# A fifth TensorE lookup column in every fourth batch, and histogram digits made inside the batch loop

### Which function is being tuned?

```python
h = (x_flat @ W_gat).reshape(M, HEADS, NUM_EXPERTS)          # M = 16384, 4 heads x 4
src = jnp.concatenate([edge_index[0], loops])
dst = jnp.concatenate([edge_index[1], loops])
a_src = (h * att_src).sum(-1)
a_dst = (h * att_dst).sum(-1)
e = leaky_relu(a_src[src] + a_dst[dst], 0.2)
e_max = segment_max(e, dst, M)
ee = exp(e - e_max[dst])
denom = segment_sum(ee, dst, M)
alpha = ee / (denom[dst] + 1e-16)
agg = segment_sum(h[src] * alpha[:, :, None], dst, M).reshape(M, 16) + b_gat
scores = layernorm(agg).reshape(M, HEADS, NUM_EXPERTS).mean(1)
# top 2 of 4 experts, softmax weights g; out = sum over experts of g * (gelu(x @ W1 + b1) @ W2 + b2)
```

### What does the change do?

The fourth batch of each round has a fifth lookup column on TensorE and one gather less on GpSimd. The digits of the destinations, made before for all 2048 edges of a lane in four passes ahead of the loop, are made for the first round ahead of it and for each next round at the end of the one before, by three operations over 64 edges of a lane. To make room, the attention's `xn2`, `x_sq` and `rest` change places in `shared` with `edge_dst`, whose words the digits overwrite as they are made, and `digit_i` gets a small buffer of its own.

```diff
-    OWN, OWNS, L1, L2 = 5, (5, 5, 5, 4), 8, 16
+    OWN, OWNS, L1, L2 = 5, (5, 5, 5, 5), 8, 16
...
-        xn2 = shared[:, 4096:4608].rearrange("p (r t d) -> p r t d", r=2, d=D)
-        x_sq = shared[:, 4608:4864].rearrange("p (t d) -> p t d", d=D)
+        xn2 = shared[:, 6144:6656].rearrange("p (r t d) -> p r t d", r=2, d=D)
+        x_sq = shared[:, 6656:6912].rearrange("p (t d) -> p t d", d=D)
         hot = shared[:, 0:2 * HUNIT * P].bitcast(BF16).rearrange("p (s u n b) -> p s u n b", s=2, u=HUNIT, b=2)
         digit = shared[:, 4096:6144].bitcast(BF16).rearrange("p (a h b) -> p a h b", h=2, b=2)
-        edge_dst = shared[:, 6144:8192].bitcast(I32)
-        digit_i = work[:, 0:EB].bitcast(I32)
+        edge_dst = shared[:, 4096:6144].bitcast(I32)
+        digit_i = sb("digit_i", [P, 32, 2, 2], I32)
...
-        rest = shared[:, 4096:6144].rearrange("p (n h e) -> p n h e", h=HD, e=EX)
+        rest = shared[:, 6144:8192].rearrange("p (n h e) -> p n h e", h=HD, e=EX)
...
             dve.wait_ge(piece_ready, PIECES)
-            pre.step(V.tensor_scalar(digit_i, edge_dst, 7, None, ALU.logical_shift_right))
-            pre.mark(V.tensor_copy(digit[:, :, 0, :], digit_i.rearrange("p (a b) -> p a b", b=2)))
-            pre.step(V.tensor_scalar(edge_dst, edge_dst, P - 1, None, ALU.bitwise_and))
-            pre.step(V.tensor_copy(digit[:, :, 1, :], edge_dst.rearrange("p (a b) -> p a b", b=2)))
+            def split_digits(chain, j):
+
+                dst = edge_dst[:, bass.ds(j * 64, 64)].rearrange("p (a b) -> p a b", b=2)
+                chain.mark(V.tensor_scalar(digit_i[:, :, 0, :], dst, 7, None, ALU.logical_shift_right))
+                chain.step(V.tensor_scalar(digit_i[:, :, 1, :], dst, P - 1, None, ALU.bitwise_and))
+                chain.step(V.tensor_copy(digit[:, bass.ds(j * 32, 32), :, :], digit_i[:, :, :, :]))
+
+            split_digits(pre, 0)
...
                         if s == 1 and not (final and g == 3):
                             expert_sums(j, h)
+                            if h == 1:
+                                split_digits(st, j + 1)
                         dve.wait_ge(run_ready, n + 1)
...
-                st.turn(j, 4 * 17)
+                st.turn(j, 4 * 17 + 3)
```

### What did one profiled run look like?

The page is one execution under the profiler, slowest core; times in us unless marked ns, Lnnn a source line. Parts: engine busy times, 40 slices in busy tenths (PEclk is TensorE's granted clock), DMA queues, the critical chain, the costliest instruction groups (busy, mean ns, idle before and its releaser), DMA issues. The chain is left out here.

```text
span 2770.0 us, 54112 instructions
## 1 busy us (share of the span) xinstructions
PE 2242.9 (81%) x19729; PEld 1939.2 (70%) x19729; DVE 2343.2 (85%) x5633; ACT 973.9 (35%) x1951; POOL 1838.7 (66%) x1863
## 2 busy tenths in 40 slices
PE   0777776179999999999999999999999999999000
PEld 0556665168888888888888888888888888887000
DVE  9999999978888888888888888887888888888577
ACT  3566656423232322232323222232323222232255
POOL 2533331177777777777777777777777777777674
PEclk9767767589999999999999999999999999999555
DMA  5111110212222222222222222222222222221343
GB/s 131 37 27 29 30 27 18 77 44 63 52 55 59 60 52 55 59 60 52 55 56 59 55 52 55 60 60 52 55 54 60 57 52 55 60 59 37 113 123 97
DMA packets 185661, 160.00 MB, mean 58 GB/s; under 512 B 87200, under 2 KB 164432, under 8 KB 184048
## 3 DMA queue, kind: packets, MB, share of 16 engines
q1 hardware_dynamic: 109600, 115.98, 13.9%
q0 software_dynamic: 58464, 36.86, 9.1%
q10 hardware_dynamic: 17408, 4.35, 0.7%
HBM read 100.61 MB, written 56.43 MB: 57 GB/s over the span
## 5 line engine op out<-in xcount | busy, mean ns | idle before, releaser
L709 POOL DMA_INDIRECT key_b<-node_table,src_i x1568 | 1539.0, 982 | 477.8 <-issue 477.8
L837 PE MATMUL ps_sort<-piece,work 128*128 128x256 bf16 x12288 | 1406.9, 273 | 20.7 <-DVE work L1297 20.7
L837 PEld LDWEIGHTS ps_sort<-piece,work 128*128 128x128 bf16 x12288 | 1190.0, 98 | 195.8 <-issue 63.3
L1025 ACT ACTIVATE ex<-expo 128x136 f32<-128x136 f32 x128 | 40.5, 316 | 1248.9 <-DVE expo L1391 1237.0
L687 POOL DMA_INDIRECT shared<-vocabulary_rows,ids x128 | 154.8, 1209 | 267.6 <-ACT X L955 194.8
L1348 DVE TENSOR_TENSOR shared<-iota,shared 128x1024 bf16<-128x1024 bf16 x512 | 319.7, 681 | 0.0
L837 PE MATMUL ps_att<-piece,work 128*128 128x256 bf16 x2304 | 267.0, 273 | 0.0
L1314 DVE TENSOR_TENSOR shared<-ps_sort,low_mask 128x512 f32<-128x512 f32 x256 | 164.8, 686 | 115.0 <-PE ps_att L837 89.0
L1297 DVE TENSOR_SCALAR work<-near_code 128x640 bf16<-128x640 bf16 (+1 forms) x1024 | 256.9, 322 | 0.0
L837 PEld LDWEIGHTS ps_att<-piece,work 128*128 128x128 bf16 x2304 | 224.0, 98 | 25.5
L1145 DVE TENSOR_TENSOR key_b<-key_a 128x1024 f32<-128x1024 f32 (+1 forms) x176 | 192.2, 1136 | 1.6
(11 more groups left out here) (262 smaller groups left out, 2585.6 us busy)
## 6 DMA issues: line engine op xcount, KB each, us to landing
spare<-row_codes SPq DMA_DIRECT2D x96, 320.0 KB
slot_rows<-orow SPq DMA_DIRECT2D x128, 204.0 KB, 2.0
key_b<-node_table,src_i POOLq DMA_INDIRECT x1568
expert_rows<-y_out SPq DMA_DIRECT2D x64, 256.0 KB
big<-expert_rows SPq DMA_DIRECT2D x8, 2048.0 KB, 7.9
spare<-row_codes SPq DMA_DIRECT2D x32, 256.0 KB
result<-shared ACTq DMA_DIRECT2D x7, 512.0 KB, 9.6
vocabulary_rows<-big SPq DMA_DIRECT2D x2, 1360.0 KB
```

The source lines that it names most:

```text
L709: pool.indirect_dma_start(grow[:, i % GROW, c, :], None, table, bass.IndirectOffsetOnAxis(ap=gidx[:, i * CH + c:i * CH + c + 1], axis=0)). ...
L837: m = pe.matmul(ps_own[s][:, c, :] if c < 4 else ps_fifth[s], onehot[:, s, l, c * P:(c + 1) * P], piece[:, k, l, :, :].rearrange("p f l -> ...
```

### What were the times without the change?

| | us |
|---|---|
| median of 3 runs (range) | 2774.71 (2772.19 to 2778.45) |
| the profiled execution, its own time | 2771.75 |
| its span | 2770.0 |
| VectorE (DVE) busy | 2343.2 (85%) |
| TensorE (PE) busy | 2242.9 (81%) |
| GpSimd (POOL) busy | 1838.7 (66%) |
| ScalarE (ACT) busy | 973.9 (35%) |
| L709, node row gathers on GpSimd, x1568 | 1539.0 busy, 477.8 between them |
| L837, lookup matmuls into `ps_sort` and `ps_att`, x14592 | 1406.9 and 267.0 busy |

### Did it help?

The kernel needs nearly the same time, 0.48% more.

| | median us | runs | ratio to before (95% interval) |
|---|---|---|---|
| before, beside it | 2771.8 | 8 | |
| changed | 2785.31 (2783.15 to 2788.46) | 8 | 1.0048 (1.0039 to 1.0057) |

The change makes the kernel slower by 13.5 us; forecast were 18.5 us and 2793 us. The forecast's time rests on the 2774.7 us of the first three runs of the kernel before, 2.9 us above the median of eight. The profiled execution took 2786.36 us over a span of 2784.6 us.

The account below looks back on a forecast made before the run. The prediction took TensorE as the bound all through the loop: first lookup at 581.5 us, 31.75 rounds of 62.7 us and 6.7 us of VectorE work reach 2579 us, 18.5 us slower in sum, so 2793 us, range 2782 to 2810.

Parts of the forecast that it names:

- TensorE becomes the bound of the loop: All through the batch loop, the twentieth column fills TensorE's 1.31 us of idle time, making rounds at least 62.6, likely 62.7 us.
- GpSimd as the bound of the kernel before: From 1000 to 2500 us, 49 gathers of 1.278 us set a round of 62.6 us; 48 would take 61.3 us.
- The start: Ahead of the loop, digit passes shrink to about 0.7 us, bringing the first lookup 4.3 us forward to 581.5 us.
- The size: At the last batch's prefix: 581.5 us, 31.75 rounds of 62.7 us and 6.7 us give 2579 us, against 2560.4 before.
- the warning: In the batch with the digits, VectorE comes within half a microsecond of TensorE's pace; some 1.6 us a round are added.
- The faster rival: In the loop, GpSimd stays the bound; 32 gathers of 1.278 us go, 41 us, giving 2734 us; chance of faster 0.09.

### Why the prediction came out right, and what in it was off

**The main cause.** Adding TensorE's twentieth lookup column to a round of four batches costs more than leaving out the gather that it replaces gives back. Without that gather and with nothing in its place the kernel took 2747.7 us, 23.7 us below the kernel before. With the column added to that (and the wider VectorE operations that go with it) it took 2781.3 us, 33.6 us more, and with the digits moved into the loop as well 2785.3 us, another 4.0 us. These are steps between four kernels, so that their sum, 13.9 us, must agree with the measured 13.5 us but for the two medians of the kernel before, 2771.4 and 2771.8 us. That the column's price is TensorE's and not VectorE's is shown by the changed kernel with 23 of the added column's 24 matmuls left out: 2747.8 us, 37.5 us less, with VectorE's work as it was.

**TensorE becomes the bound of the loop: right.** The prediction filled TensorE's idle time of an early round with the added column and got 62.6 us as the least for a round, 62.7 us as likely. Measured were rounds of 62.6 us with the whole change, where TensorE was busy 99.9% of the time from 1250 to 2500 us, and of 62.4 us with the column alone, where it was busy without a gap. GpSimd had finished its gathers 42.7 us before the last batch needed them. This is the step that carried the forecast. A column takes 2.62 us, 109 ns for each of 24 matmuls of 256 columns. The Trainium skill, page "TensorE: Matmul & The Clock Gate", section "Back-to-back issue gap", gives the gap of isolated matmuls at the full clock as columns / 2.4 + 2.5 ns, which makes 109.2 ns here: the trace, a stream of weight loads and matmuls, agrees.

**GpSimd as the bound of the kernel before: right for the end, not for the pace of the first third.** The prediction took GpSimd's 62.6 us a round, from 1000 to 2500 us, as the pace. In fact batches went by at 61.3 us a round until 1204 us, with one wait for gathers of 0.27 us, and at 62.4 us after that. GpSimd begins at 542.4 us, and its gathers of the first batch were ready 27.3 us before they were needed. At 63.7 us a round against 61.3 us that lead was down to 3.0 us after ten rounds. Since GpSimd gathers without a gap to 2558.9 us, its chain sets the end all the same: with the digits in the loop and no added column, the early rounds took 61.8 us, and the last batch came at 2558.7 us against 2560.4 us. Batch by batch, the changed kernel loses about 1.4 us in each of the first ten rounds (it is 3.4 us ahead at the first batch and 10.3 us behind at batch 40) and about 0.25 us in each later one, to 16.0 us at the last batch. The forecast did not need this split, because it took the end before from a row and built the end after from TensorE's rounds; a reader who had scaled the late pace alone would have expected almost no loss.

**The start: right, a little too large.** Digits for one round only were to bring the first lookup 4.3 us forward. The digits did shrink by 4.3 us. ScalarE's work that VectorE waits for ahead of them ended 0.6 us later in that execution, and the first batch stood 3.4 us earlier.

**The size: one term a little too large.** The prediction's sum was a first lookup at 581.5 us, 31.75 rounds of 62.7 us and 6.7 us behind them, 2579 us in all. Measured were 582.4 us, 31.75 rounds of 62.6 us (3.3 us less in all) and 6.7 us: 2576.5 us. Another 1.5 us are in the stretch after the loop, 208.1 us against 209.6 us in the two profiled executions, which the prediction took as unchanged. They lie in one place: GpSimd's idle time ahead of the first gather of that stretch is 4.06 us before and 2.23 us in the changed kernel. It is 4.04 us in the other kernel with 1568 gathers and 2.21 to 2.23 us in all that have 1536; why is open. So of the 23.7 us that leaving out the gather gave, 21.9 us came in the loop.

**The digits in the loop: the warning was right, and small.** The prediction said that VectorE would come within half a microsecond of TensorE's pace in the batch with the digits. It went past it: the digits took 1.34 us, 0.66 us of it idle time at the turn of the loop, while the histogram's one-hots, which VectorE makes behind them, were ready only 0.96 us before TensorE needed them. TensorE's weight loads then waited 0.35 us a round, and rounds grew by 0.25 us. Put one batch earlier, where VectorE waited 1.9 us for its next lookup, the digits cost nothing that shows: 2776.7 us against 2785.7 us for the changed kernel on the same chip, 9.0 us less. So the digits belong to the loss with 4.0 us where they stand, the 3.4 us of the earlier start already taken off. With them moved, the kernel is still slower than before, by a ratio of 1.0020 (1.0011 to 1.0029).

**The faster rival (2734 us): out.** It priced 32 gathers at 1.278 us each, 41 us. Leaving them out gave 23.7 us. The gathers that remain grow longer: with their pauses all 1568 took 2016.8 us before, 1.286 us each, and the 1536 took 1993.9 us, 1.298 us each, which is 22.9 us less and not 41. TensorE's rounds of 61.3 us would not have allowed more than about that either, as 31.75 of them from the first batch at 591.4 us end at 2537.7 us, 22.7 us before the end of the loop before.

### What carries over to other kernels?

Before work is moved from one engine to another, write down for both how long a round takes when that engine alone sets the pace: here 62.4 us of gathers against 61.3 us on TensorE, of which 1.3 us were idle, so that a lump of 2.6 us could not be placed on the second without overshooting. A producer that starts early and runs ahead through buffers hides that it is slower; look at its consumer's waits early and late in the loop, as one mean over the loop mixes two bounds. Small work put into a loop goes into the batch in which its engine waits longest for another one. The room that it has is the time until another engine needs what comes behind it, here 0.96 us, and that can be less than the engine's own wait, here 1.21 us.

### What did the runs show of the hardware?

GpSimd's gathers have no fixed price. From 1000 to 2500 us the mean was 973 ns in the kernel before and 989 ns in the changed one, at a constant 0.30 us between two. In that stretch of the changed kernel, gathers that ran for more than half of their time beside VectorE's one-hot comparison for the histogram (bf16, 128x1024, both inputs in SBUF) took 1151 ns in the mean (153 gathers), those that met none of it 949 ns (787 gathers), the others 1023 ns (219). Gathers whose longest neighbour on VectorE was the masking of lookups, which has one of its two inputs in PSUM, took 944 ns (172). An example, a gather inside such comparisons, and the next one beside their end:

```profile
1516.42 2.51 DVE L1352 TENSOR_TENSOR shared<-iota,shared 128x1024 bf16<-128x1024 bf16 x4
1516.66 1.25 POOL L709 DMA_INDIRECT key_b<-node_table,src_i  x1 [0.30 <-issue]
1518.21 0.94 POOL L709 DMA_INDIRECT key_b<-node_table,src_i  x1 [0.30 <-issue]
```

The change, which cut a round from 49 gathers to 48, shortened GpSimd's whole gather phase from 1539.0 + 477.8 = 2016.8 us to 1523.0 + 468.1 = 1991.1 us: 25.7 us, not 32 x 1.278 = 41. No experiment varied the overlap alone, so that the comparison causes the stretch is a reading and not shown.

The Trainium skill, page "SBUF — State Buffer", section "Who interferes with whom", says that GpSimd and VectorE share a port pair and that a VectorE instruction with two SBUF inputs contends with a GpSimd instruction that reads SBUF; each gather here reads its 128 offsets from there. The 1151 ns against 949 ns agree with that. The section also infers that such an operation, which takes only the read side, does not hold up the writing of descriptors. If nothing but that writing counts for a gather, the numbers point the other way.
